# Attention scores of the second block computed in 32x64 tensor-engine tiles in two ordered groups, with the context's normalisation and two bias products moved

## The chip, the cores and the metric

The kernel runs on one core of one Trainium2 chip, in float32. A core has a matrix engine (TensorE, PE in the rows; its weight loads are PEld), a vector engine (VectorE, DVE), a scalar engine (ScalarE, ACT), GpSimd (POOL) and a queue engine (SyncE, SP) that issues DMAs. The metric is the device time in microseconds (us) of one launch, as the median of several runs.

## What is computed

Two transformer blocks run one after the other over 16 sequences of 64 tokens with 128 features, 16 heads of 8 dimensions. Each has self-attention, cross-attention to a context of 64 tokens, and a feed-forward network. Cut to what matters:

```python
x = x0_block(x, cond, ctx)        # first block: rotary embedding on q and k
# second block
x_norm = ln(x) * (1 + scale_a) + shift_a
q, k, v = split(x_norm @ W_qkv + b_qkv)
x = x + gate_a * (softmax(q k^T * scale) v @ W_proj + b_proj)
q_c = ln(x) @ W_qc + b_qc
k_c, v_c = split(ln(ctx) @ W_kvc + b_kvc)
x = x + (softmax(q_c k_c^T * scale) v_c @ W_cproj + b_cproj)
x_norm2 = ln(x) * (1 + scale_m) + shift_m
x = x + gate_m * (gelu(x_norm2 @ W_mlp1 + b_mlp1) @ W_mlp2 + b_mlp2)
```

The gates gate_a and gate_m depend on the sequence alone, and ln(ctx) depends on nothing that the kernel computes.

## The kernel before

Two sequences of 64 tokens make a pair and fill 128 partitions; there are eight pairs. The work is a list of 48 items, `g = 8 * kind + pair`, for the kinds SELF0, CROSS0, FFN0, SELF1, CROSS1, FFN1 (items 0-7, 8-15, and so on up to 40-47). The ROPE kinds are SELF0 and CROSS0, the first block's attention. Each engine runs its own program, a loop `for t in steps()`, and in step `t` it does stage n of item `t - n`. The order inside a step is written by hand in those loops, and semaphores tie the engines together.

For an attention item g the stages are: statistics on DVE in step g-2 and `rstd` (a power on POOL) with `z`, the normalised input, in step g-1; the transpose `T_ps` (L901) on PE and the modulated copy `xnT` on ACT in step g; the projections into `QK_ps` on PE, their copies with bias `qkT` (L541) and the values `VM` (L557) on ACT in step g+1; in step g+2 `spread_q` on POOL (L424) and `scores` on PE. `spread_q` multiplies q with a mask, so that `QM` holds for each of 8 heads a copy of q in which the other heads' rows are zero; 64 rows of the array (8 heads) are contracted against 512 columns (8 heads of 64 queries), in four 64x64 tiles for the two halves of the heads and the two sequences. Step g+3: `column_maxima` (mk, L745, over 128x1024) and `join_maxima` (mx, L755) on DVE, then SP's DMA of mx into `flat`. Step g+4: PE subtracts the maxima in the score banks (`take_maxima`, L984), ACT takes exponentials P (L579), and PE multiplies them with the values (`weigh_values`, 32 small products in 32-column tiles, O_ps from VM and P). Step g+5: `rden` and `o` on DVE, `turn_output` on PE (L1013), `copy_output` oT on ACT (L588). Step g+6: `block_output`, the gate product `gy` (L811) for SELF1 and FFN1, and the residual sum `x` (L821).

`ST_ps` has two score buffers, so `scores` of an item waits for the exponentials of the item two before it. `weigh_values` waits for the copy oT of the item before it, since both use O_ps. A feed-forward item has two products of 8 matrix instructions each and no scores.

In steps in which an item g+1 or g+2 is of kind CROSS1 (steps 30 to 39), DVE's `statistics` and `normalise` also do the context's pair: one more instruction of each of four kinds, and POOL one more power. `add_bias` on POOL (L451, L455) adds the output bias to x, for gated kinds first multiplied with the gate. `gate_rep` holds the gates on all partitions and comes by way of DRAM, in `spread_gates`, after step 20 (`DIT_STEP`).

## Time and profile before

| | us |
|---|---|
| median of 3 runs | 189.35 (189.24 to 190.22) |
| the profiled execution, its own time | 189.45 |
| its span in the trace | 187.6 |
| PE busy | 168.4 (90%) |
| DVE busy | 153.0 (82%) |
| ACT busy | 125.4 (67%) |
| POOL busy | 122.5 (65%) |

The granted TensorE clock is full throughout. All five programs walk the same steps, so a time per step can be read off from any instruction that occurs once in each. Shares of busy time say little here: in the attention steps several engines are near their limit, and the start times in the timeline tell which of them is waited for.

### The profile page before, as it was taken

The numbers are of one execution on the slowest core, as the hardware profiler recorded it, in microseconds if no ns is written. First come the engines' busy times: TensorE is split into PE (matmuls) and PEld (weight loads), VectorE is DVE, ScalarE is ACT, GpSimd is POOL, SyncE is SP. The second block draws the span as 40 slices with busy tenths as digits, with TensorE's granted clock in tenths as the row PEclk, the third lists the DMA queues.
The fourth block names the chain that finished last, engine by engine and source line by source line (L and its number), as shares of the span: only waits on it lengthen the run. The fifth ranks groups of instructions, "written<-read, shape, count | busy, mean of one in ns | idle before, by whom it ended". The sixth has DMA issues, their size and how long they took to land. (4 is left out here: it accounts for less than half of the span.)

```text
span 187.6 us, 8038 instructions
## 1 busy us (share of the span) xinstructions
PE 168.4 (90%) x3038; PEld 119.0 (63%) x3038; DVE 153.0 (82%) x501; ACT 125.4 (67%) x361; POOL 122.5 (65%) x196
## 2 busy tenths in 40 slices
PE   6999988999989998899999798986799999898994
PEld 2575655666655564679996455654566656577993
DVE  5479989999999999887626979999999998968533
ACT  3746966776566455476888778666667778469861
POOL 4457566668876876324439979997688877834720
PEclk9999999999999999999999999999999999999999
DMA  4996000000000000000900000000000000000101
GB/s 111 372 402 216 5 5 5 7 2 7 5 7 7 5 5 2 9 5 11 211 8 0 5 4 9 5 7 5 2 7 5 2 5 10 5 7 0 31 28 56
DMA packets 8749, 7.51 MB, mean 40 GB/s; under 512 B 2916, under 2 KB 7432, under 8 KB 8712
## 3 DMA queue, kind: packets, MB, share of 16 engines
q1 hardware_dynamic: 8240, 6.90, 12.4%
q8 instruction: 24, 0.39, 0.9%
q10 hardware_dynamic: 472, 0.11, 0.5%
q14 instruction: 13, 0.11, 0.2%
HBM read 6.21 MB, written 0.54 MB: 36 GB/s over the span
## 5 line engine op out<-in xcount | busy, mean ns | idle before, releaser
L424 POOL TENSOR_TENSOR QM<-qkT,const 128x512 f32<-128x512 f32 x64 | 65.8, 1049 | 30.3 <-DVE qkT L737 17.6
L579 ACT ACTIVATE P<-ST_ps 128x1024 f32<-128x1024 f32 x32 | 32.8, 1025 | 39.3 <-PE ST_ps L984 39.3
L433 POOL TENSOR_TENSOR rstd<-var,minus_half 128x1 f32<-128x1 f32 x56 | 30.9, 557 | 22.2 <-DVE var L701 22.2
L745 DVE TRANSPOSE_TENSOR_REDUCE mk<-ST_ps 128x32 f32<-128x1024 f32 x32 | 40.0, 1249 | 1.7 <-PE ST_ps L866 1.1
L866 PE MATMUL QK_ps<-xnT,w 128*128 128x128 f32 x224 | 32.6, 281 | 0.6 <-ACT hT L600 0.5
L984 PE MATMUL ST_ps<-flat,negsel 128*128 128x512 f32 x64 | 23.4, 447 | 7.6 <-DMA flat<-mx 7.2
L866 PEld LDWEIGHTS QK_ps<-xnT,w 128*128 128x128 f32 x224 | 29.0, 196 | 1.5 <-issue 1.2
L866 PE MATMUL ST_ps<-QM,qkT 64*64 64x512 f32 x192 | 26.9, 614 | 1.1 <-ACT P L579 1.0
L866 PEld LDWEIGHTS O_ps<-VM,P 128*32 128x32 f32 x1536 | 15.4, 110 | 18.4 <-issue 18.3
L522 ACT ACTIVATE xnT<-T_ps,mod_shift,mod_scale 128x64 f32<-128x64 f32 x72 | 25.3, 408 | 1.2 <-PE T_ps L901 0.6
L713 DVE TENSOR_SCALAR z<-x,mv,rstd 128x128 f32<-128x128 f32 x34 | 13.1, 385 | 7.3 <-POOL rstd L433 6.4
L866 PE MATMUL O_ps<-VM,P 128*32 128x18 f32 x1536 | 17.7, 187 | 0.3 <-ACT oT L588 0.3
L984 PEld LDWEIGHTS ST_ps<-flat,negsel 128*128 128x128 f32 x64 | 9.5, 188 | 11.0 <-DMA flat<-mx 10.6
L755 DVE TENSOR_TENSOR mx<-mk 32x32 fp32r<-32x32 f32 x64 | 14.5, 226 | 2.0
L557 ACT ACTIVATE VM<-QK_ps 64x64 f32<-64x64 f32 x64 | 14.3, 223 | 0.6
L901 PE MATMUL T_ps<-const,z 128*128 128x128 f32 x56 | 14.6, 283 | 0.0
L695 DVE BATCH_NORM_STATS2 stats<-x 128x6 f32<-128x128 f32 x48 | 13.6, 284 | 0.8 <-DMA x<-in_x 0.8
L866 PE MATMUL VY_ps<-w,oT 128*128 128x128 f32 x64 | 12.4, 275 | 0.0
L1013 PE MATMUL O_ps<-const,o 128*128 128x128 f32 x32 | 9.5, 298 | 3.0 <-DVE o L777 3.0
L901 PEld LDWEIGHTS T_ps<-const,z 128*128 128x128 f32 x56 | 7.9, 141 | 6.1 <-DVE z L713 1.8
L600 ACT ACTIVATE hT<-QK_ps,vec 128x128 f32<-128x128 f32 x32 | 9.2, 369 | 2.8 <-PE QK_ps L866 2.8
L866 PEld LDWEIGHTS VY_ps<-w,oT 128*128 128x128 f32 x64 | 9.7, 192 | 1.8
(87 smaller groups left out, 292.5 us busy)
## 6 DMA issues: line engine op xcount, KB each, us to landing
w<-in_w SPq DMA_DIRECT2D x2, 512.0 KB, 7.7
gate_rep<-gate_rows SPq DMA_DIRECT2D x2, 512.0 KB, 6.1
ctxT<-in_ctxT SPq DMA_DIRECT2D x1, 512.0 KB, 6.4
w<-in_w SPq DMA_DIRECT2D x2, 256.0 KB, 7.4
ctx<-in_ctx SPq DMA_DIRECT2D x1, 512.0 KB, 10.1
flat<-mx SPq DMA_DIRECT2D x32, 8.0 KB
out_x<-x SPq DMA_DIRECT2D x8, 64.0 KB, 1.5
w<-in_w SPq DMA_DIRECT2D x1, 448.0 KB, 5.7
```

What stands on the lines that cost most here:

```text
L424: nc.gpsimd.tensor_tensor(QM[:, a % 3, b], q, hp_mask, ALU.mult).then_inc(qm_ready, 1)
L433: nc.gpsimd.tensor_tensor(rstd[:, g % 2, i:i + 1], var[:, g % 2, i:i + 1], minus_half[:], ALU.pow).then_inc(rstd_done, 1)
L522: i = nc.scalar.activation(xnT[:, g % 3, 0, b], T_ps[:, S * b:S * b + S], ACT.Identity, scale=mod_scale[:, k, 2 * p + b:2 * p + b + 1], bi ...
L557: i = nc.scalar.activation(VM[at:at + 64, m % 4, b, :, VC * h2:VC * h2 + HD], value_tile(g)[64 * b:64 * b + 64, 64 * h2:64 * h2 + 64].rear ...
L579: nc.scalar.activation(P[:, a % 2].rearrange("p b h s -> p (b h s)"), ST_ps[:, 1024 * (a % 2):1024 * (a % 2) + 1024], ACT.Exp, scale=SCALE ...
L695: nc.vector.bn_stats(stats[:, g % 2, i], src[:, p]).then_inc(stats_done, 1)
L713: nc.vector.tensor_scalar(z[:, g % 2, i], src[:, p], mv[:, g % 2, i, 0:1], rstd[:, g % 2, i:i + 1], ALU.subtract, ALU.mult).then_inc(z_rea ...
L745: nc.vector.tensor_reduce(mk[:, a % 2], ST_ps[:, 1024 * (a % 2):1024 * (a % 2) + 1024].rearrange("p (j q) -> p q j", q=32), AX.X, ALU.max, ...
L755: nc.vector.tensor_tensor(mx[32 * c:32 * c + 32, a % 2], mk[64 * c:64 * c + 32, a % 2], mk[64 * c + 32:64 * c + 64, a % 2], ALU.max).then_ ...
L866: return nc.tensor.matmul(out, lhsT, rhs, start=first, stop=last)
L901: mm = nc.tensor.transpose(T_ps[:, 128 * i:128 * i + 128], z[:, g % 2, i], ident)
L984: i = nc.tensor.matmul(ST_ps[:, at:at + 512], negsel[:, b], flat[:, a % 2], start=False, stop=True, skip_group_check=True)
```

## The change

There are five edits. (1) In SELF1 and CROSS1, `scores` runs in two groups of four products, each with 32 rows (4 heads) against 256 columns; the second group (`half` 1) waits for the first (`s_half_done`) and writes the other 256 columns of the same banks. The first group stands ahead of `turn_output`, the second behind it. (2) `QM` is built for 4 heads instead of 8, so each mask product is 128x256. (3) The context's statistics, powers and normalised values for all pairs are computed in steps 21 to 26. (4) The output bias times the gate is computed once in `set_gates` (on 16 rows) and spread with the gates, in four DMAs of 512 KB instead of two. (5) ACT adds the bias of q and k ahead of `copy_output`, and POOL waits for q's copy alone. Beside these, `statistics(28)` stands one step later on DVE, and POOL's mask product of item 26 waits for the maxima of item 24.

```diff
+CONTEXT_STEP = 21
+CONTEXT_STATISTICS = {CONTEXT_STEP + n: (2 * n, 2 * n + 2) for n in range(4)}
...
+    c[p, C_HQ + (p // HD) % 4] = 1.0
...
-                sp.wait_ge(rows_ready, 1)
-                sp.dma_start(gate_d[:], gate[:]).then_inc(gate_stored, 16)
+                sp.wait_ge(rows_ready, 2)
+                sp.dma_start(gate_d[:], gate[:].rearrange("p m n d -> p (m n d)")).then_inc(gate_stored, 16)
                 sp.wait_ge(gate_stored, 16)
...
+                for m in range(2):
+                    for b in range(2):
+                        sp.dma_start(gate_rep[64 * b:64 * b + 64, m].rearrange("p q n d -> p q (n d)"),
...
+                if g == SELF1 * PAIRS + 2:
+                    wait(pool, mx_ready, 2 * (a - 1))
...
-                    wait(pool, qk_copied, plain_index(g) + 1)
+                    wait(pool, q_copied, plain_index(g) + 1)
+                mask, heads = (hp_mask, 8) if kind(g) in ROPE else (quarter_mask, 4)
                 for b in range(2):
-                    q = qkT[:, a % 3, 0, b, :].unsqueeze(1).broadcast_to([128, 8, S])
-                    nc.gpsimd.tensor_tensor(QM[:, a % 3, b], q, hp_mask, ALU.mult).then_inc(qm_ready, 1)
+                    q = qkT[:, a % 3, 0, b, :].unsqueeze(1).broadcast_to([128, heads, S])
+                    nc.gpsimd.tensor_tensor(QM[:, a % 3, b, 0:heads], q, mask, ALU.mult).then_inc(qm_ready, 1)
...
+            def invert_context_deviations():
+
+                pool.wait_ge(ctx_var_done, 1)
+                nc.gpsimd.tensor_tensor(ctx_rstd[:], ctx_var[:], minus_half[:].broadcast_to([128, PAIRS]), ALU.pow).then_inc(ctx_rstd_done, 1)
...
-                    nc.gpsimd.tensor_tensor(gated_bias[:, m % 2], gate_rep[:, p, 0 if kind(g) == SELF1 else 1], bias,
-                                            ALU.mult).then_inc(bias_gated, 1)
-                    pool.wait_ge(bias_gated, m + 1)
-                    bias = gated_bias[:, m % 2]
...
                 if valid(t) and not modulated_by_vector(t):
                     modulate(t)
+                if attn(t - 1) and kind(t - 1) not in ROPE:
+                    add_qk_bias(t - 1)
                 if attn(t - 5) and not copied_by_vector(t - 5):
                     copy_output(t - 5)
-                if attn(t - 1) and kind(t - 1) not in ROPE:
-                    add_qk_bias(t - 1)
...
+                dve.wait_ge(rows_ready, 1)
+                dve.wait_ge(loaded["out_bias"], 16)
+                nc.vector.tensor_tensor(gate[:, :, 1], gate[:, :, 0], out_bias[:], ALU.mult).then_inc(rows_ready, 1)
...
+                if t == CONTEXT_STEP + 5:
+                    normalise_context(4, 8)
+                if t == SELF1 * PAIRS + 3:
+                    statistics(t + 1)
                 if valid(t + 1) and not scaled(t + 1):
                     normalise(t + 1)
...
-                if valid(t + 2):
+                if valid(t + 2) and t != SELF1 * PAIRS + 2:
                     statistics(t + 2)
...
+                if t in CONTEXT_STATISTICS:
+                    context_statistics(*CONTEXT_STATISTICS[t])
+                if t == CONTEXT_STEP + 3:
+                    context_deviations()
+                if t == CONTEXT_STEP + 4:
+                    normalise_context(0, 4)
...
+                if kind(g) not in ROPE:
+                    for half in halves:
+                        if half:
+                            wait(pe, s_half_done, plain_index(g) + 1)
+                        for b in range(2):
+                            wait(pe, qm_ready, 2 * a + b + 1)
+                            at = 1024 * (a % 2) + 512 * b + 256 * half
+                            for h2 in range(2):
+                                row, to = 64 * h2 + 32 * half, 64 * half_of(h2, b)
+                                i = nc.tensor.matmul(ST_ps[to:to + 64, at:at + 256], keys[row:row + 32, b],
+                                                     QM[row:row + 32, a % 3, b, 0:4].rearrange("p h s -> p (h s)"),
+                                                     start=half == 0, stop=True, skip_group_check=True)
+                    i.then_inc(s_done if 1 in halves else s_half_done, 1)
+                    return
...
                 if attn(t - 1):
                     project(t - 1)
+                if attn(t - 2) and kind(t - 2) not in ROPE:
+                    scores(t - 2, (0,))
                 if attn(t - 5):
                     turn_output(t - 5)
...
                 if attn(t - 2):
-                    scores(t - 2)
+                    scores(t - 2, (0, 1) if kind(t - 2) in ROPE else (1,))
```

On PE, in a step of SELF1 (here step 31), the kernel before has the projections, the turned output and then the scores in one run. [waits ...] names the semaphores.

```order
L866 MATMUL QK_ps<-w,xnT 128x128
L1013 MATMUL O_ps<-const,o 128x128 [waits o_divided]
L866 MATMUL ST_ps<-QM,qkT 64x512 [waits qm_ready,p_ready]
L866 MATMUL ST_ps<-QM,qkT 64x512
L866 MATMUL ST_ps<-QM,qkT 64x512 [waits qm_ready]
L866 MATMUL ST_ps<-QM,qkT 64x512
L866 MATMUL O_ps<-VM,P 32x18 [waits o_ready,v_ready,p_ready]
```

The changed kernel, in the same step:

```order
L906 MATMUL QK_ps<-w,xnT 128x128
L1017 MATMUL ST_ps<-QM,qkT 64x256 [waits qm_ready,p_ready]
L1017 MATMUL ST_ps<-QM,qkT 64x256
L1017 MATMUL ST_ps<-QM,qkT 64x256 [waits qm_ready]
L1017 MATMUL ST_ps<-QM,qkT 64x256
L1068 MATMUL O_ps<-const,o 128x128 [waits o_divided]
L1017 MATMUL ST_ps<-QM,qkT 64x256 [waits qm_ready,s_half_done,p_ready]
L1017 MATMUL ST_ps<-QM,qkT 64x256
L1017 MATMUL ST_ps<-QM,qkT 64x256 [waits qm_ready]
L1017 MATMUL ST_ps<-QM,qkT 64x256
L906 MATMUL O_ps<-VM,P 32x18 [waits o_ready,v_ready,p_ready]
```

The turned output now stands between two groups of scores, and a wait for the first group ahead of the second.

On DVE, at the first maxima of SELF1 (steps 26 and 27), the kernel before has the statistics of item 28 between `z` of item 27 and the maxima mk of item 24:

```order
L713 TENSOR_SCALAR z<-x,mv,rstd 128x128 [waits rstd_done,t_done]
L695 BN_STATS stats<-x 128x6 [waits z_ready,x_ready]
L698 BN_AGGR mv<-stats 128x2 [waits stats_done]
L701 TENSOR_SCALAR var<-mv 128x1 [waits mv_done]
L745 TENSOR_REDUCE mk<-ST_ps 128x32 [waits mx_ready,s_done]
L755 TENSOR_TENSOR mx<-mk 32x32 [waits flat_ready_0,max_done]
```

The changed kernel there:

```order
L743 TENSOR_SCALAR ctx_z<-ctx,ctx_mv,ctx_rstd 128x128 [waits ctx_rstd_done]
L743 TENSOR_SCALAR ctx_z<-ctx,ctx_mv,ctx_rstd 128x128 x3
L722 TENSOR_SCALAR z<-x,mv,rstd 128x128 [waits rstd_done,t_done]
L775 TENSOR_REDUCE mk<-ST_ps 128x32 [waits mx_ready,s_done]
L785 TENSOR_TENSOR mx<-mk 32x32 [waits flat_ready_0,max_done]
L785 TENSOR_TENSOR mx<-mk 32x32
L851 TENSOR_TENSOR x<-x,VY_ps 128x128 [waits biased,y_done]
L709 BN_STATS stats<-x 128x6 [waits z_ready,x_ready]
```

The maxima now follow `z` at once, four context normalisations stand ahead of it, and the statistics of item 28 come behind the residual sum.

## Rows read from the trace of the kernel before

**Rows 1.** Timeline, DVE, one step with context work, steps 35 to 36

```profile
139.83 1.25 DVE L745 TRANSPOSE_TENSOR_REDUCE mk<-ST_ps 128x32 f32<-128x1024 f32 x1
...
141.58 0.40 DVE L755 TENSOR_TENSOR mx<-mk 32x32 fp32r<-32x32 f32 x2
...
142.60 0.34 DVE L713 TENSOR_SCALAR z<-x,mv,rstd 128x128 f32<-128x128 f32 x1
...
142.86 0.34 DVE L713 TENSOR_SCALAR z<-ctx,mv,rstd 128x128 f32<-128x128 f32 x1
...
143.92 1.25 DVE L745 TRANSPOSE_TENSOR_REDUCE mk<-ST_ps 128x32 f32<-128x1024 f32 x1
```

**Rows 2.** Timeline, DVE, step 40, without context work

```profile
157.86 0.40 DVE L713 TENSOR_SCALAR z<-x,mv,rstd 128x128 f32<-128x128 f32 x1
...
158.79 1.25 DVE L745 TRANSPOSE_TENSOR_REDUCE mk<-ST_ps 128x32 f32<-128x1024 f32 x1
```

**Rows 3.** Timeline, PE and ACT, step 36 of the same stretch as rows 1

```profile
141.40 0.39 PE L866 MATMUL QK_ps<-w,xnT 128*128 128x128 f32 x2
...
141.62 0.31 PE L1013 MATMUL O_ps<-const,o 128*128 128x128 f32 x1
...
141.86 1.09 PE L866 MATMUL ST_ps<-QM,qkT 64*64 64x512 f32 x8
141.97 0.37 ACT L588 ACTIVATE oT<-O_ps,vec 128x128 f32<-128x128 f32 x1
...
142.88 0.74 PE L866 MATMUL O_ps<-VM,P 128*32 128x18 f32 x64
...
144.02 0.73 PE L984 MATMUL ST_ps<-flat,negsel 128*128 128x512 f32 x2 [0.40 <-DMA flat<-mx]
```

**Rows 4.** Timeline, PE, steps 28 to 29 and the first step without scores

```profile
107.76 1.09 PE L866 MATMUL ST_ps<-QM,qkT 64*64 64x512 f32 x8
...
109.44 0.73 PE L984 MATMUL ST_ps<-flat,negsel 128*128 128x512 f32 x2
...
111.29 1.09 PE L866 MATMUL ST_ps<-QM,qkT 64*64 64x512 f32 x8 [0.22 <-ACT P L579]
...
163.37 0.72 PE L984 MATMUL ST_ps<-flat,negsel 128*128 128x512 f32 x2 [0.22 <-DMA flat<-mx]
```

**Rows 5.** Timeline, POOL and DVE, step 32, a mask product beside a context normalisation

```profile
124.71 2.05 POOL L424 TENSOR_TENSOR QM<-qkT,const 128x512 f32<-128x512 f32 x2
124.75 1.08 DVE L713 TENSOR_SCALAR z<-ctx,mv,rstd 128x128 f32<-128x128 f32 x1
```

**Rows 6.** Groups of instructions with shapes apart: POOL's products and the context's z

```profile
L424 POOL TENSOR_TENSOR QM<-qkT,const 128x512 f32<-128x512 f32 x64 | 65.8, 1049 | 30.3 <-DVE qkT L737 17.6 <-PE ST_ps L866 7.1 <-ACT qkT L541 5.5
...
L451 POOL TENSOR_TENSOR gated_bias<-gate_rep,bias_rep 128x128 f32<-128x128 f32 x16 | 7.4, 460 | 0.5 <-POOL x L455 0.5
...
L713 DVE TENSOR_SCALAR z<-ctx,mv,rstd 128x128 f32<-128x128 f32 x8 | 4.2, 523 | 0.0
```

**Rows 7.** Timeline, PE and DVE, steps 26 to 28, the first scores of SELF1

```profile
99.49 1.24 PE L866 MATMUL ST_ps<-QM,qkT 64*64 64x512 f32 x8 [0.17 <-issue]
...
100.21 0.40 DVE L713 TENSOR_SCALAR z<-x,mv,rstd 128x128 f32<-128x128 f32 x1 [4.14 <-POOL rstd L433]
...
101.14 1.25 DVE L745 TRANSPOSE_TENSOR_REDUCE mk<-ST_ps 128x32 f32<-128x1024 f32 x1
...
102.42 0.90 DVE L755 TENSOR_TENSOR mx<-mk 32x32 fp32r<-32x32 f32 x2
...
105.43 0.73 PE L984 MATMUL ST_ps<-flat,negsel 128*128 128x512 f32 x2 [1.23 <-DMA flat<-mx]
```

**Rows 8.** Timeline, DVE and PE, steps 23 to 24, in FFN0

```profile
90.52 0.40 DVE L713 TENSOR_SCALAR z<-x,mv,rstd 128x128 f32<-128x128 f32 x1 [0.59 <-POOL rstd L433]
...
92.41 0.27 PE L901 MATMUL T_ps<-const,z 128*128 128x128 f32 x1
```

**Rows 9.** The page's DMA issues: KB of each, us from issue to landing

```profile
gate_rep<-gate_rows SPq DMA_DIRECT2D x2, 512.0 KB, 6.1
```

More of the change, by code:

```diff
@@ L699, in statistics @@
[L699 to L702 removed]
+                wait(dve, z_ready, g - 1)
+                nc.vector.bn_stats(stats[:, g % 2], x[:, p]).then_inc(stats_done, 1)
+                dve.wait_ge(stats_done, g + 1)
+                nc.vector.bn_aggr(mv[:, g % 2], stats[:, g % 2]).then_inc(mv_done, 1)
@@ L949, in project_context, with scores @@
                 i.then_inc(ctx_v_done, 1)
-            def scores(g):
+            def scores(g, halves=(0, 1)):
                 a = attention_index(g)
```

145 lines of the change are left out of this document (79 added, 66 removed).

## The prediction

> **What bounds the kernel now.** I read the timeline first and used start times, since all engines walk the same steps. As the mark of a step I take the start of the first maxima product (L984). It stands at 109.44 in step 29 and at 163.37 in step 42, the first step without scores [rows 4]. The 13 steps between, all with scores of the second block, take 53.93 us, 4.15 each. Before them lie 109.44 us and behind them 24.2 us of a span of 187.6.
>
> Three things can set such a step. DVE: its maxima (mk) start at 139.83 and again at 143.92, so a step with context work takes 4.09 [rows 1], and in it the matrix engine stands idle for 0.40 us waiting for the maxima's DMA [rows 3]. So in steps 31 to 39 DVE is the bound, and PE waits. PE with the exponentials: the scores follow the mark by 1.85, because they wait for P [rows 4], and the next mark can follow the scores by 1.68 [rows 4], so 3.53 is PE's own shortest step. The loop through both score buffers: mark to scores 1.85, scores 1.02 (141.86 to 142.88) [rows 3], about 0.07 to mk, mk to mx 1.75 [rows 1], mx to the next mark but one 2.44 [rows 1, 3]. That is 7.1 for two steps, 3.57 for one.
>
> DVE also loses time to POOL. The context's z took 1.08 us where it started 0.04 behind a mask product, and ended as that product (1.05 of the 2.05 for two) ended [rows 5]; undisturbed it takes 0.34 [rows 1], and the mean over eight is 0.52 [rows 6].
>
> **Context work out of the attention steps.** From z to the next mk DVE takes 1.32 with the context's four instructions (142.60 to 143.92) [rows 1] and 0.93 without (157.86 to 158.79) [rows 2]. So DVE's step falls from 4.09 to 3.70. The long waits as in rows 5 go too, since a mask product no longer meets a second z. The work reappears in steps 21 to 26. There each of four steps gets two statistics and two aggregations. I estimate 0.75 us by the 0.27-us kind of instruction, bounded by 0.4 (twice the difference of 0.39 less the z) and 1.1. What hides it is the distance from z to its transpose: z of item 24 starts at 90.52 and its transpose at 92.41, 0.4 of which is the z itself, so 1.5 us are free [rows 8]. DVE's delay adds up over the four steps to about 1 us, so I cost it at nothing; at the upper end it would cost 0.5. The eight context normalisations fall into the 4.14 us in which DVE waits for rstd [rows 7].
>
> **Mask products half as wide.** A POOL product of 128x512 takes 1.049 and one of 128x128 0.460 [rows 6]; on the line between them 128x256 takes 0.66, so two take 1.3 instead of 2.1. In the steady steps nobody waits for POOL: scores start later than the product by a good step. What it is worth there is that a DVE instruction caught behind it loses at most 0.66 instead of 1.05.
>
> That DVE and POOL exclude each other is how the Trainium skill puts it too (SBUF — State Buffer, Who interferes with whom: whoever starts first holds the shared port pair for its whole instruction). By that rule, the trace agrees in rows 5.
>
> **Gated bias and the gates.** 16 POOL products of 0.46 go [rows 6], all of them beside other work. The added gate product on DVE in step 20 costs some 0.4 us at a place where DVE then waits for PE. The DMAs double from 1 MB to 2 MB; one such pair lands in 6.1 us [rows 9]. They are issued near 88, the first pair (which SELF1 needs) lands near 94.5, and its first reader is POOL near 99. The second pair lands by about 101, ahead of the first flat DMA near 102. Cost nothing; if the queue ran slower, up to 1 us.
>
> **The scores in two groups.** Here the change costs. A full group of eight instruction records takes 1.02 [rows 3]. Two records of 128 columns take 0.22 (141.40 to 141.62) [rows 3], so one pass over 512 columns takes 0.44 and the two passes 0.88; four tiles run at once (serially it would be 3.5), and 0.14 is left for start and drain. A half group streams 256 columns twice, 0.44, and pays the 0.14 again: 0.58. The trace has no 32-row tile; the bounds are 0.51 (exactly half of 1.02) and 1.02 (no faster than now). I take 0.58, built from the nearest rows.
>
> The order matters more. Before, turn_output (0.24 to the scores [rows 3]) lay in the time in which PE waits for P anyway. Now the first group stands ahead of it and takes up that wait, and turn_output comes behind P. The step becomes: mark to first group 1.85, group 0.58, turned output 0.24, group 0.58, scores' end to the next mark 0.66 (1.68 less 1.02) [rows 4]. Sum 3.91. The wait for s_half_done is covered by the turned output. Behind the second group are queued the value products and the next maxima product, and ACT's exponentials wait for those. The two-step loop becomes 1.85 + 1.40 + 0.07 + 1.75 + 2.44 = 7.51, 3.76 a step. DVE needs 3.70. So **PE becomes the bound at 3.91**, above what a step without context work costs now (111.29 less 107.76, 3.53 [rows 4]) and below the 4.09 and more of the context steps.
>
> 13 steps of 3.91 are 50.8 instead of 53.9: **-3.1 us**.
>
> ACT's new order delays the copy oT: it can start 0.35 behind the turned output and takes 0.37 [rows 3], so it ends about 0.72 + 1.85 + 0.58 = 3.15 behind the mark, and the value products want it at 3.25. It is covered by 0.1 us. If that cover is gone by 0.2, each step costs 0.1 more.
>
> **The entry into SELF1.** Before, POOL's 2.04 us of mask products hold back rstd, z starts at 100.21 only, statistics follow, and mk starts at 101.14 though its scores ended about 100.6; then mx takes 0.90 in place of 0.40 behind a mask product, and PE waits 1.23 for the DMA [rows 7]. After: the first scores end near 100.5 (two groups back to back, 1.25), mk starts at 100.6, mx at 101.9 and undisturbed, the mark of step 28 at 101.9 + 2.44 = 104.3, 1.1 earlier. Of that some is given back by step 29: the statistics of item 28 now lie between these maxima and the next ones, which I get at 106.2 for mx, so the mark of step 29 comes at 108.7 instead of 109.44: **-0.7 us** (bounds 0 and -1.2).
>
> The tail of 24.2 us has no scores and no context work; FFN1 there waits for PE and ACT, and POOL's missing product saves nothing. 0.
>
> **Sum.** -3.1 - 0.7 = -3.8 of the profiled execution's 189.45 gives 185.65; the median lies 0.1 lower than that execution, so I say 185.6.
>
> **Rivals.** (A) The half group costs more. The break-even is where 13 steps of 2.75 + 2h equal 53.93 + 0.7, which is h = 0.73: above it the kernel is slower. With h = 1.02 the step is 4.79, 62.3 in all, and the time 197.1. Such an h would come if two row tiles that write one bank took turns: two tiles at a time, 4 x 0.22 + 0.14 = 1.02. Against it speaks that the present four tiles are just such pairs, and they end in 1.02 where turns would need 1.9 [rows 3]. What speaks for some excess is that the change adds two more switches of tile shape a step. I give h above 0.73 a chance of 0.13.
>
> The Trainium skill has this rule (PSUM — Partial Sum Buffer, PSUM bank collisions raise a hardware error): row tiles may not access one bank at the same time. By that rule one would expect turns; the trace speaks against it for disjoint partitions. For the two halves, which share partitions, the change orders them itself.
>
> (B) PE is not the bound, because the groups are short or overlap what surrounds them: then the loop and DVE remain, 3.70 to 3.76. 13 x 3.73 is 48.5, with the entry -6.1, time 183.2. It needs h of 0.50 or less. Chance 0.15.
>
> (C) A middle course: oT comes too late, or switches of shape cost 0.1 each, so that a step takes 4.05 to 4.2 and the entry gives nothing; 13 x 4.12 is 53.6, time 189.0, and 187.5 where the entry gain holds in part. Chance 0.17, about half of it within 0.5% of now.
>
> **How the numbers follow.** The forecast (steps of 3.8 to 4.05, 184 to 187.4) gets 0.55, B 0.15, A 0.13, C 0.17. The likeliest is 185.6. The range of 8 in 10 takes in the forecast, most of B and most of C: 183.3 to 189.0. A change below 0.5% (0.95 us, 188.4 to 190.3) can hardly be measured. Faster by more: 0.55 + 0.15 + 0.08 = 0.78; the same 0.10; slower 0.12.
>
> **What would show it.** In the new trace: marks 3.9 apart in steps 29 to 42, with PE's wait for flat gone and its waits for P before the first group; each group 0.58 from its start to what follows; DVE idle for some 0.2 a step ahead of mk, released by the scores; mask products of 0.66; mk of item 24 near 100.6 and mark 28 near 104.3; marks in FFN0 unmoved. Wrong would be: groups above 0.73, marks below 3.8, PE waiting for oT ahead of the value products, or a slower FFN0.

## The result, and the profile after

The changed kernel takes 188.81 us (median of 20 runs, 187.70 to 189.38) against 189.31 us before in the same comparison. The ratio is 0.9957, with a 95% interval of 0.9944 to 0.9970: a gain of 0.5 us where 3.8 were forecast. A ratio here is taken over a kernel's fast runs, those within 1.5% of its fastest. The profiled execution took 188.07 us, with a span of 185.9, against 189.45 and 187.6.

The page of the changed kernel, its parts on the span, on the busy time of each engine, on the DMA queues and on DMA issues:

```profile
span 185.9 us, 8294 instructions
...
PE 170.1 (91%) x3166; PEld 121.5 (65%) x3166; DVE 150.7 (81%) x495; ACT 125.9 (68%) x361; POOL 98.5 (53%) x173
...
q8 instruction: 25, 0.41, 0.9%
...
gate_rep<-gate_rows SPq DMA_DIRECT2D x4, 512.0 KB, 9.2
```

POOL lost 24 us of work (122.5 to 98.5) and DVE 2.3. PE, which was the busiest already, gained 1.7. So the change relieves the other engines and loads the one that was busiest.

The two steps that answer to [rows 3], in the timeline of PE (columns: start, duration, both in us, engine, line, operation, out<-in, tile or shape, count, and in brackets the idle time before it and what ended it):

```profile
137.39 0.73 PE L1039 MATMUL ST_ps<-flat,negsel 128*128 128x512 f32 x2
...
138.85 0.39 PE L906 MATMUL QK_ps<-w,xnT 128*128 128x128 f32 x2
139.24 0.66 PE L1017 MATMUL ST_ps<-QM,qkT 32*64 32x256 f32 x8
139.83 0.33 PE L1068 MATMUL O_ps<-const,o 128*128 128x128 f32 x1
140.19 0.66 PE L1017 MATMUL ST_ps<-QM,qkT 32*64 32x256 f32 x8
140.78 0.74 PE L906 MATMUL O_ps<-VM,P 128*32 128x18 f32 x64
141.45 0.73 PE L1039 MATMUL ST_ps<-flat,negsel 128*128 128x512 f32 x2
...
143.29 0.66 PE L1017 MATMUL ST_ps<-QM,qkT 32*64 32x256 f32 x8
143.88 0.33 PE L1068 MATMUL O_ps<-const,o 128*128 128x128 f32 x1
144.14 0.66 PE L1017 MATMUL ST_ps<-QM,qkT 32*64 32x256 f32 x8
144.76 0.73 PE L906 MATMUL O_ps<-VM,P 128*32 128x18 f32 x64
145.42 0.74 PE L1039 MATMUL ST_ps<-flat,negsel 128*128 128x512 f32 x2
```

From mark to mark there are 4.06 us and then 3.97. No row waits for `flat` any more: PE sets these steps. Taken apart, the first is 1.85 to the first group, 0.59 to the turned output, 0.36 to the second group, 0.59 to the value products and 0.67 to the next mark. The second is 1.84, 0.59, 0.26, 0.62 and 0.66. The part that alternates by more than 0.03 is the turned output's (0.36 and 0.26). The weight loads show how (the same timeline for PEld, same columns):

```profile
139.24 0.21 PEld L1017 LDWEIGHTS ST_ps<-QM,qkT 32*64 32x64 f32 x8 [0.19 <-ACT P L597]
139.83 0.14 PEld L1068 LDWEIGHTS O_ps<-const,o 128*128 128x128 f32 x1 [0.39 <-issue]
140.16 0.24 PEld L1017 LDWEIGHTS ST_ps<-QM,qkT 32*64 32x64 f32 x8 [0.19 <-issue]
...
144.14 0.21 PEld L1017 LDWEIGHTS ST_ps<-QM,qkT 32*64 32x64 f32 x8
```

The first group starts when P is there, as the forecast said. The second starts after 0.19 of "issue" in the first step, in which PE waits for nothing that the profile shows, and without it in the next. In the program, `scores` issues its waits again for the second group: three in every item (one for P, two for the mask products), and in every second item a fourth, for the feed-forward's copies. A run without them is below.

VectorE beside it, and the mask product on POOL (timeline of each, same columns). They answer to [rows 1] and [rows 5]. The first two rows are of step 31, the others of steps 36 and 37:

```profile
119.55 0.34 DVE L722 TENSOR_SCALAR z<-x,mv,rstd 128x128 f32<-128x128 f32 x1
...
120.75 1.25 DVE L775 TRANSPOSE_TENSOR_REDUCE mk<-ST_ps 128x32 f32<-128x1024 f32 x1 [0.25 <-PE ST_ps L1017]
...
139.92 0.64 DVE L722 TENSOR_SCALAR z<-x,mv,rstd 128x128 f32<-128x128 f32 x1
...
141.09 1.25 DVE L775 TRANSPOSE_TENSOR_REDUCE mk<-ST_ps 128x32 f32<-128x1024 f32 x1
...
143.86 0.75 DVE L722 TENSOR_SCALAR z<-x,mv,rstd 128x128 f32<-128x128 f32 x1
...
145.14 1.25 DVE L775 TRANSPOSE_TENSOR_REDUCE mk<-ST_ps 128x32 f32<-128x1024 f32 x1
```

```profile
139.86 1.19 POOL L440 TENSOR_TENSOR QM<-qkT,const 128x256 f32<-128x256 f32 x2 [1.51 <-ACT qkT L560]
```

In step 36 the normalisation z starts 0.06 behind a mask product and takes 0.64 instead of 0.34; in step 37 it takes 0.75. There the maxima are 3.93 and 4.05 behind the ones before and wait for nothing, so DVE has no slack. That holds for three steps only (35 to 37). In the other ten of the 13 steps from mark 29 on, z takes 0.34 and the maxima wait 0.25 to 0.74 us for the scores, 4.7 us in all. Two mask products take 1.18 to 1.19, about 0.6 each.

The entry into SELF1, which answers to [rows 7] (timelines of PE and of DVE, same columns):

```profile
99.36 0.66 PE L1017 MATMUL ST_ps<-QM,qkT 32*64 32x256 f32 x8 [0.18 <-issue]
100.30 0.66 PE L1017 MATMUL ST_ps<-QM,qkT 32*64 32x256 f32 x8 [0.28 <-PE ST_ps L1017]
...
104.73 0.73 PE L1039 MATMUL ST_ps<-flat,negsel 128*128 128x512 f32 x2 [0.41 <-DMA flat<-mx]
```

```profile
101.02 1.25 DVE L775 TRANSPOSE_TENSOR_REDUCE mk<-ST_ps 128x32 f32<-128x1024 f32 x1 [1.66 <-PE ST_ps L1017]
```

Here the groups stand back to back, since there is no turned output yet. The second starts 0.94 behind the first, 0.28 of it idle for the first group's own notice. DVE is free early, as intended, and waits 1.66 for these scores. Mark 28 is 0.70 earlier than before, mark 29 (109.31) only 0.13. No wait for `flat` stands ahead of mark 29: between the two marks PE works through the products of step 28, with two more groups 0.94 apart, and comes to the mark no earlier.

**Where the time went, profiled execution against forecast.** The forecast of 185.65 against 188.07 leaves 2.4. The 13 steps from mark 29 to mark 42 (109.31 to 161.49) took 52.18, not 50.8: 1.4. The entry gave 0.13, not 0.7: 0.6. Behind mark 42 the span has 24.4 us, not 24.2: 0.2. Outside the span lie 2.17 us, not 1.85: 0.3 (2.5 by rounding). The median lies 0.7 above this execution: over the 20 runs the median span is 186.3, and the time outside the span 2.4, ranging from 1.75 to 2.96. In the kernel before it was 1.76 to 1.88 in every run that was made beside the experiments.

### The profile page after: what moved, and what is told of

Its sections match the earlier page's. It is cut to its first block, busy times and chain, and to the rows that moved or that the text cites. A ratio compares the mean times of both kernels' runs of the same rounds, so it can differ in the third digit from the quotient of the medians.

```text
span 185.9 us, 8294 instructions
## 1 busy us (share of the span) xinstructions
PE 170.1 (91%) x3166; PEld 121.5 (65%) x3166; DVE 150.7 (81%) x495; ACT 125.9 (68%) x361; POOL 98.5 (53%) x173
## 4 chain that ended last, share of the span: by engine, by line
PE 53%; DVE 20%; issue 14%; DMA 7%; ACT 4%; SPq 1%; DVEq 0%; ACTq 0%
PE ST_ps L1017 10%; PE O_ps L906 10%; PE QK_ps L906 8%; PE ST_ps L1039 7%; PE ST_ps L906 7%; PE VY_ps L906 6%; DVE mk L775 4%; DMA ctxT<-in_ctxT 3%; DMA flat<-mx 3%; DVE turned L756 3%; ACT P L597 3%; DVE mx L785 2%; PE O_ps L1068 2%; DVE stats L709 2%; PE T_ps L939 2%
## 5 line engine op out<-in xcount | busy, mean ns | idle before, releaser
L440 POOL TENSOR_TENSOR QM<-qkT,const 128x512 f32<-128x512 f32 (+1 forms) x64 | 51.7, 830 | 44.4 <-ACT qkT L560 25.0
L446 POOL TENSOR_TENSOR rstd<-var,minus_half 128x1 f32<-128x1 f32 x48 | 26.5, 551 | 28.7 <-DVE var L713 28.7
L906 PE MATMUL QK_ps<-xnT,w 128*128 128x128 f32 x224 | 32.0, 277 | 0.6 <-ACT hT L618 0.5
L906 PEld LDWEIGHTS QK_ps<-xnT,w 128*128 128x128 f32 x224 | 28.2, 192 | 1.3 <-issue 0.9
L1017 PE MATMUL ST_ps<-QM,qkT 32*64 32x256 f32 x256 | 21.1, 398 | 2.7 <-ACT P L597 1.1
L939 PE MATMUL T_ps<-const,z 128*128 128x128 f32 x48 | 13.5, 282 | 0.7 <-ACT xnT L541 0.7
L785 DVE TENSOR_TENSOR mx<-mk 32x32 fp32r<-32x32 f32 x64 | 12.1, 189 | 2.0
L1017 PEld LDWEIGHTS ST_ps<-QM,qkT 32*64 32x64 f32 x256 | 6.9, 129 | 8.7 <-ACT P L597 3.9
L560 ACT ACTIVATE qkT<-QK_ps,vec 128x128 f32<-128x128 f32 x32 | 10.1, 377 | 1.4 <-PE QK_ps L906 1.4
```

What stands on the lines that cost most here:

```text
L440: nc.gpsimd.tensor_tensor(QM[:, a % 3, b, 0:heads], q, mask, ALU.mult).then_inc(qm_ready, 1)
L446: nc.gpsimd.tensor_tensor(rstd[:, g % 2:g % 2 + 1], var[:, g % 2:g % 2 + 1], minus_half[:], ALU.pow).then_inc(rstd_done, 1)
L785: nc.vector.tensor_tensor(mx[32 * c:32 * c + 32, a % 2], mk[64 * c:64 * c + 32, a % 2], mk[64 * c + 32:64 * c + 64, a % 2], ALU.max).then_ ...
L906: return nc.tensor.matmul(out, lhsT, rhs, start=first, stop=last)
L939: mm = nc.tensor.transpose(T_ps[:, 0:128], z[:, g % 2], ident)
L1017: i = nc.tensor.matmul(ST_ps[to:to + 64, at:at + 256], keys[row:row + 32, b], QM[row:row + 32, a % 3, b, 0:4].rearrange("p h s -> p (h s)" ...
```

## The experiments

The kernel before was run beside each, with medians of 189.28 to 189.37. "Rest" means a run's time less its span.

### One full group of scores

The changed kernel with the scores as they were before, in one group of 64x64 tiles with full mask products; the other edits stay.

```diff
-                mask, heads = (hp_mask, 8) if kind(g) in ROPE else (quarter_mask, 4)
+                mask, heads = hp_mask, 8
...
-                if kind(g) not in ROPE:
+                if False:
...
-                if attn(t - 2) and kind(t - 2) not in ROPE:
-                    scores(t - 2, (0,))
```

> The changed kernel with its scores of the second block put back into one group of four 64x64 products of 512 columns behind the turned output, and the mask products 128x512 again; all else as changed. The output is the same. Theory (PE's two groups set the changed kernel's step of 4.01 us): PE's own step falls to 1.85 + 1.02 + 0.67 = 3.54, so DVE sets it. DVE needs 3.70 if no mask product catches its z; in the changed kernel z starts 0.06 us behind a mask product and takes 0.64 instead of 0.34, so with a product of 1.05 us I expect z near 1.1 and steps of 4.2 where that meeting happens (eight steps with a gate product) and 3.6 elsewhere: 13 steps of about 51, time 187.5 to 189. Rival (the meeting does not happen at the new speed, or costs little): 13 steps of 3.65, 47.5, time near 184.

190.83 us, ratio 1.0081 (1.0046 to 1.0117), rest 1.8: above the 187.5 to 189 expected, and slower than before. Most of the 13 steps took 3.5 to 4.5 us, but two took 6.75 and 5.18. The long one, in the timelines of DVE, POOL and PE (same columns):

```profile
135.53 2.04 DVE L785 TENSOR_TENSOR mx<-mk 32x32 fp32r<-32x32 f32 x2
```

```profile
135.48 2.04 POOL L440 TENSOR_TENSOR QM<-qkT,const 128x512 f32<-128x512 f32 x2 [0.51 <-ACT qkT L560]
```

```profile
139.77 1.22 PE L1039 MATMUL ST_ps<-flat,negsel 128*128 128x512 f32 x2 [2.19 <-DMA flat<-mx]
```

The joined maxima, 0.40 us of work, started 0.05 behind the mask products and took 2.04, as long as both; PE then waited 2.19 for them. This is the exclusion of [rows 5], on an operation that sits on the critical loop. So with the other edits DVE's short instructions fall beside the mask products, and the half-wide products keep that cheaper. What the split itself costs PE needs a kernel without such collisions.

### The two groups alone, on the kernel before

```diff
+                mask, heads = (hp_mask, 8) if kind(g) in ROPE else (quarter_mask, 4)
...
+                if attn(t - 2) and kind(t - 2) not in ROPE:
+                    scores(t - 2, (0,))
...
-                    scores(t - 2)
+                    scores(t - 2, (0, 1) if kind(t - 2) in ROPE else (1,))
```

> The kernel before with the scores in two ordered groups of 32x64 tiles and 128x256 mask products, and nothing else; the context work stays in steps 30 to 39, ACT's order too. Theory: PE's step is 3.96 to 4.06 everywhere, DVE's 4.09 in the context steps; the long stops of 1 us in steps 32 and 33 shrink with the shorter mask product. 13 steps of 4.1 are 53.3 against 53.9, and the entry loses 0.5: time within 0.7 us of before, 188.8 to 190. Rival (halving the mask product is what saved time, by ending the stops between POOL and DVE): 186.5 to 188.

190.49 us, ratio 1.0062 (1.0040 to 1.0084), span 187.5 to 188.4, rest 2.4 to 2.95. Steps 30 to 39, with the context's work in them, took 3.96 to 4.53; the long 5.31 and 4.83 of before are gone, but the short steps (3.56 to 3.83) are now 3.98 to 4.05. The split alone makes the kernel 1.2 us slower, 0.4 of it inside the span (median 187.9 against 187.5), the rest outside. Neither the 188.8 to 190 expected nor the rival's gain came.

### The second group without its repeated waits

The second group of the changed kernel issues again the waits for P, for the feed-forward's copies and for the mask products, which the first has passed. Here they are issued once.

```diff
-                wait(pe, p_ready, a - 1)
-                if a % 2 == 0:
+                if 0 in halves:
+                    wait(pe, p_ready, a - 1)
+                if a % 2 == 0 and 0 in halves:
...
-                            wait(pe, qm_ready, 2 * a + b + 1)
+                            if not half:
+                                wait(pe, qm_ready, 2 * a + b + 1)
```

> The changed kernel without the waits in front of the second group that the first group has already made (P, gelu, masks); only the wait for the first group stays. In the changed kernel the second group starts 0.26 us behind the turned output in one step and 0.36 in the next, in turn, and the steps are 3.97 and 4.06. Theory (the repeated waits are what PE's queue spends the difference on, since an even item has one more of them): all steps 3.97 or less, 13 steps shorter by 0.6 us, time lower by 0.6. Rival (the order of score buffers or the wait for the first group causes the alternation): unchanged 3.97 and 4.06.

187.45 us, ratio 0.9894 (0.9872 to 0.9917), span 185.7, rest 1.8. All 13 steps from mark 29 on are 3.96 to 3.99. The turned output of the step shown above, in PE's timeline:

```profile
139.78 0.33 PE L1070 MATMUL O_ps<-const,o 128*128 128x128 f32 x1
140.04 0.66 PE L1019 MATMUL ST_ps<-QM,qkT 32*64 32x256 f32 x8
...
143.76 0.33 PE L1070 MATMUL O_ps<-const,o 128*128 128x128 f32 x1
144.02 0.66 PE L1019 MATMUL ST_ps<-QM,qkT 32*64 32x256 f32 x8
```

It is 0.26 now, where it was 0.36, and in the next step 0.26 as before. So three repeated waits cost nothing that shows here, and the fourth, which only every second item has, costs 0.1 us, though all of them are satisfied long since. The steps then take 3.97. In the medians this removes 0.6 us of span and, beyond it, 0.6 us of rest.

### The turned output ahead of both groups

```diff
-                if attn(t - 2) and kind(t - 2) not in ROPE:
-                    scores(t - 2, (0,))
                 if attn(t - 5):
                     turn_output(t - 5)
+                if attn(t - 2) and kind(t - 2) not in ROPE:
+                    scores(t - 2, (0,))
```

> The changed kernel with the turned output placed ahead of both score groups, not between them. Theory: the two groups do not overlap and their second start is held by a wait, so that two groups back to back cost 1.53 us (0.94 from start to start and 0.59 for the last) as at items 24 to 26 of the changed kernel, rather than the 0.59 + 0.24 to 0.36 + 0.59 = 1.42 to 1.54 with the turned output between. A step is then 1.85 + 1.53 + 0.26 for the turned output + 0.67 = 4.1 to 4.3, the span 187 to 190. Rival, that the wait for the first half's notice is short when it stands behind nothing (the 1.25 us for both groups that the prediction assumed): step 3.9 to 4.0 and a span no longer than that of the changed kernel (186). The entry into SELF1 moves in neither.

188.77 us, ratio 0.9963 (0.9947 to 0.9979): the same as the changed kernel, with steps of 3.9 to 4.13. The rest was 1.75 to 1.91 in seven of its twelve runs and 2.47 to 2.83 in the other five. In PE's timeline:

```profile
139.46 0.66 PE L1017 MATMUL ST_ps<-QM,qkT 32*64 32x256 f32 x8
140.41 0.66 PE L1017 MATMUL ST_ps<-QM,qkT 32*64 32x256 f32 x8 [0.29 <-PE ST_ps L1017]
```

The turned output is back in the wait for P, where it costs nothing, and the groups lie 0.95 apart instead. From the first group's start to the value products there are 1.54 us both ways. The distance of two ordered groups is thus set by the notice between them, 0.35 behind the first one's 0.6, and the turned output merely fills it. The expected 4.1 to 4.3 a step counted the turned output twice: it had been in the 1.85 before. The rival's step of 3.9 to 4.0 came nearer, but not by its reason, since its 1.25 for the pair did not show.

### 64 rows, still in two groups

```diff
-                                row, to = 64 * h2 + 32 * half, 64 * half_of(h2, b)
+                                row, to = 64 * h2, 64 * half_of(h2, b)
...
-                                                     QM[row:row + 32, a % 3, b, 0:4].rearrange("p h s -> p (h s)"),
+                                                     QM[row:row + 64, a % 3, b, 4 * half:4 * half + 4].rearrange("p h s -> p (h s)"),
```

> The changed kernel with 64-row tiles again, mask products of full width, and still two ordered groups, each of 256 columns. It tells the row size of the tiles from the ordering of the groups. Theory: the time of a group follows from its columns and its fixed cost, not from whether its tiles have 32 or 64 rows, so group 1 to the turned output stays 0.59 and a step that DVE does not hold is 3.97 to 4.06. The full-width mask products (1.05 us each) are back, so some steps are of 4.4 us or more, as with one full group (where two steps took 6.75 and 5.18): span 188 to 191, time 190 to 192. Rival (32-row tiles are slower or faster by themselves): group 1 to the turned output differs from 0.59 by over 0.05, in steps that are not held.

194.1 us, ratio 1.0243 (1.0188 to 1.0297), above what was expected: the full-width mask products brought three long steps (6.57, 6.52, 5.39), in two of them by the mechanism of the first experiment (the joined maxima took 1.83 and 2.00 beside them, and PE waited 2.20 and 2.34). The question it was built for is answered by its undisturbed steps, in PE's timeline:

```profile
138.12 0.66 PE L1017 MATMUL ST_ps<-QM,qkT 64*64 64x256 f32 x8
138.72 0.33 PE L1068 MATMUL O_ps<-const,o 128*128 128x128 f32 x1
```

0.60 from the group to the turned output, against 0.59. So tiles of 32 rows cost what tiles of 64 rows cost. The same 256 columns, in the same two ordered groups, take the same time.

### The context's normalisation back in its steps

The changed kernel, with statistics, power and normalisation of the context in steps 30 to 39 as before.

```diff
+                if cross:
+                    nc.vector.bn_stats(ctx_stats[:, p], ctx[:, p]).then_inc(ctx_stats_done, 1)
...
+                if kind(g) == CROSS1:
+                    p = g % PAIRS
+                    dve.wait_ge(ctx_rstd_done, p + 1)
+                    nc.vector.tensor_scalar(ctx_z[:, p], ctx[:, p], ctx_mv[:, p, 0:1], ctx_rstd[:, p:p + 1],
...
-                if t in CONTEXT_STATISTICS:
-                    context_statistics(*CONTEXT_STATISTICS[t])
```

> The changed kernel with the context's normalisation back in the steps of CROSS1, one more instruction of each kind per pair on DVE and one more power on POOL, as before the change; two score groups and all else as changed. Theory: DVE's own step rises by 0.39 to 4.09 and with z caught behind a mask product to 4.4; nine or ten steps longer by 0.1 to 0.4: time higher than the changed kernel by 1 to 3 us, above before. Rival (PE alone sets the step, the context work is hidden): the same as the changed kernel within 0.5 us.

191.67 us, ratio 1.0117 (1.0087 to 1.0147): 2.9 us slower than the changed kernel, with steps up to 5.14. The longest and what stands just ahead of it, in the timelines of DVE and PE:

```profile
128.25 0.64 DVE L735 TENSOR_SCALAR z<-x,mv,rstd 128x128 f32<-128x128 f32 x1
128.81 0.65 DVE L740 TENSOR_SCALAR ctx_z<-ctx,ctx_mv,ctx_rstd 128x128 f32<-128x128 f32 x1
...
131.94 0.81 DVE L803 TENSOR_TENSOR mx<-mk 32x32 fp32r<-32x32 f32 x2
...
134.77 0.73 PE L1049 MATMUL ST_ps<-flat,negsel 128*128 128x512 f32 x2 [1.02 <-DMA flat<-mx]
```

Both normalisations and then the joined maxima meet mask products, half-wide as they are, and PE waits 1.02 us for the maxima. So this edit carries the gain of the change, and more than all of it.

### Mask products behind the normalisation

The full-width kernel of the first experiment with one wait more, so that a mask product never starts ahead of the step's z.

```diff
                 wait(pool, s_done, a - 2)
+                if g > SELF1 * PAIRS + 2 and kind(g) not in ROPE:
+                    wait(pool, z_ready, g + 3)
```

> The kernel with one full-width score group and full mask products (190.83 us, two steps of 6.75 and 5.18 us), with one wait more: GpSimd's mask products of an item start only when VectorE's normalisation of the step is done, so that the normalisation never starts beside one. Theory (those steps are long because the normalisation is stopped behind a mask product and the maxima come after it): steps of 3.6 to 4.0 us throughout, span 182 to 185, time 184 to 187, below both kernels. Rival (GpSimd's two mask products of 2.1 us then come too late for the scores): steps of 4.2 to 4.6 us, span 189 to 192.

185.22 us, ratio 0.9770 (0.9739 to 0.9800), span 182.7 to 184.3, rest 1.8. The steps of 6.75 and 5.18 are gone (3.81 and 3.79 there), and the 13 steps are 3.53 to 4.33. Four of them, of 3.96 to 4.15, have a wait that the halves had hidden. PE's timeline in the one from 113.81 to 117.78:

```profile
117.12 0.73 PE L908 MATMUL O_ps<-VM,P 128*32 128x18 f32 x64 [0.37 <-ACT oT L608]
```

oT comes late; edit (5) puts the biases of q and k ahead of it, and the next run takes that back.

### The same, with oT copied first

```diff
-                if attn(t - 1) and kind(t - 1) not in ROPE:
-                    add_qk_bias(t - 1)
                 if attn(t - 5) and not copied_by_vector(t - 5):
                     copy_output(t - 5)
+                if attn(t - 1) and kind(t - 1) not in ROPE:
+                    add_qk_bias(t - 1)
```

> The full-width kernel whose mask products wait for the normalisation (185.22 us, span 182.7 to 184.3), with the order on ScalarE taken back: the previous item's output is copied to oT ahead of the q and k biases. In that kernel TensorE waits 0.37 us for oT in each step of 3.97 us. Theory: the wait is the cost of that order at full width; with oT first those steps fall to 3.6 to 3.7, five or six of them, span 181 to 183, time 183 to 184.5. Rival: the mask products (from 112.47, 0.1 us after the k bias at the earliest) come 0.35 us later and with them the scores; then the steps stay 3.9 to 4.1 and the span 183 to 185.

183.82 us, ratio 0.9714 (0.9696 to 0.9731), span 181.7 to 182.5: the fastest kernel of this study, 5.0 us below the changed one. PE's timeline:

```profile
134.93 0.73 PE L1041 MATMUL ST_ps<-flat,negsel 128*128 128x512 f32 x2
...
136.61 0.27 PE L1070 MATMUL O_ps<-const,o 128*128 128x128 f32 x1
136.81 1.09 PE L908 MATMUL ST_ps<-QM,qkT 64*64 64x512 f32 x8
137.83 0.74 PE L908 MATMUL O_ps<-VM,P 128*32 128x18 f32 x64
138.95 0.73 PE L1041 MATMUL ST_ps<-flat,negsel 128*128 128x512 f32 x2 [0.38 <-DMA flat<-mx]
```

Against it the price of the split can be read. From mark to scores there are 1.88 (the turned output inside it), scores to value products 1.02, and 0.74 to the next mark once the 0.38 for `flat` are taken off: 3.64. With two groups it is 1.85 + 1.54 (or 1.47) + 0.67: 4.06 (or 3.97). Over the 13 steps from mark 29 on, this kernel took 48.21 us (3.71 a step) and the changed one 52.18 (4.01). So the split costs 0.3 us a step. It also buys something, narrower mask products, but here an ordering wait on POOL does their work: in these 13 steps z takes 0.34 to 0.40 throughout. The two kernels differ in that wait and in ScalarE's order as well; the order is tested in the changed kernel below, the wait was not. PE's rows show no idle time in the changed kernel's steps 30 to 40, so I would expect nothing of it there.

### Only that wait, on the kernel before

```diff
                 wait(pool, s_done, a - 2)
+                if g > SELF1 * PAIRS + 2 and kind(g) not in ROPE:
+                    wait(pool, z_ready, norms_before(g + 3))
```

> The kernel before with nothing changed but one wait: the mask products of SELF1 and CROSS1 start behind the step's normalisations. Theory that the long steps of before (4.5, 5.31, 4.83 in items 32 to 35) are normalisations stopped by the mask products: they fall to 4.1 or less and the span from 187.5 to 184 to 186, the time to 186 to 188. Rival that GpSimd, which there has two powers and two shifts more in each context step, becomes the bound once it waits: no gain or slower, 189 to 192.

189.33 us, ratio 1.0002 (0.9990 to 1.0013): nothing. The 5.31 and 4.83 became 4.54 and 4.43, but the 4.08s of before became 4.2 to 4.4. DVE's timeline in steps 32 to 34:

```profile
124.53 0.55 DVE L715 TENSOR_SCALAR z<-x,mv,rstd 128x128 f32<-128x128 f32 x1
...
126.06 1.25 DVE L747 TRANSPOSE_TENSOR_REDUCE mk<-ST_ps 128x32 f32<-128x1024 f32 x1
...
129.03 0.55 DVE L715 TENSOR_SCALAR z<-x,mv,rstd 128x128 f32<-128x128 f32 x1
...
130.56 1.25 DVE L747 TRANSPOSE_TENSOR_REDUCE mk<-ST_ps 128x32 f32<-128x1024 f32 x1
```

The maxima are 4.50 apart with no idle time, so DVE is full. z now starts with POOL's sum for the output bias (both at 124.53) and takes 0.55. The theory that the stops alone made these steps long falls. The wait gained only in the kernel where the context's work was out of these steps.

### The gated bias back on POOL

```diff
+                    nc.gpsimd.tensor_tensor(gated_bias[:, n_gated % 2], gate_rep[:, m, p, 0], bias_rep[:, BIASES[kind(g)]],
+                                            ALU.mult).then_inc(bias_gated, 1)
+                    pool.wait_ge(bias_gated, n_gated + 1)
+                    bias = gated_bias[:, n_gated % 2]
```

> The changed kernel with the product of gate and output bias back on GpSimd, one 128x128 product (about 0.46 us) more per item of SELF1 and FFN1; the four gate transfers stay. Theory of the prediction (this part is worth nothing, since TensorE bounds these steps and GpSimd has 1 us idle in each): span 185.9 to 186.9 as in the changed kernel. Rival: the longer GpSimd queue delays the mask products into the next normalisation, and the entry or steps 29 to 34 grow; span 187 to 190.

189.28 us, ratio 0.9984 (0.9968 to 1.0000), span 186.65 in the median against 186.3 of the changed kernel. The steps are unchanged, at 3.97 and 4.06. In the profiles the whole difference is in the entry: mark 29 stands at 110.12 against 109.31. There POOL goes from item to item without a pause, and item 26's mask products start at 105.48 instead of 104.70. The rival's mechanism is right for the entry and wrong for the steps.

### oT copied first, in the changed kernel

```diff
-                if attn(t - 1) and kind(t - 1) not in ROPE:
-                    add_qk_bias(t - 1)
                 if attn(t - 5) and not copied_by_vector(t - 5):
                     copy_output(t - 5)
+                if attn(t - 1) and kind(t - 1) not in ROPE:
+                    add_qk_bias(t - 1)
```

> The changed kernel with the order on ScalarE taken back (oT ahead of the q and k biases). Theory: with two groups TensorE reaches the second group 0.3 us after oT is done, so the order costs and gives nothing on that side; the mask products start about 0.3 us later, which the narrow product (0.6 us each) has room for; span 185.5 to 186.9. Rival: mask products 0.3 us later meet the next normalisation and DVE, as busy as TensorE, becomes the bound: steps over 4.1, span over 187.

188.92 us, ratio 0.9978 (0.9960 to 0.9995), median span 186.55. The order on ScalarE, worth 1.4 us at full width (185.22 to 183.82), makes no difference that can be told here.

### A longer program: 28 and 12 instructions

This starts from the kernel without the repeated waits (187.45 us, span 185.7, rest 1.8), and adds to it:

```diff
             raise_clock(2)
+            for _ in range(14):
+                matmul(ST_ps[:, 1536:1544], warm[:, 0:128], warm[:, 0:8])
```

> The changed kernel without the second group's repeated waits (187.45 us, span 185.7, 1.75 us outside the span) plus 14 tiny matmuls of 8 columns at the very start, where TensorE waits for other engines: its program is 28 instructions longer and its work is the same. Theory of the longer program (one more fetch of instructions after the last instruction, costing 0.6 us outside the span): the span stays 185.7 within 0.2, the rest rises from 1.75 to 2.4 and the time to 188.0 to 188.2; the trace shows one more instruction fetch after the last instruction. Rival (the 0.6 us hangs on the waits themselves or on chance): rest 1.75, time 187.45.

Six of the twelve runs took 189.7 to 190.4; the ratio of 1.0030 (1.0012 to 1.0049) is theirs, and leaves out the other six, of 193.3 to 194.7. The span was 187.3 to 188.7, not 185.7: the tiny matmuls were not harmless. Two windows of 3 us near the start, columns busy time of PE, PEld, DVE, ACT and POOL with counts, granted clock, DMA share, GB/s:

```profile
6.00:9.00 3.00, 3.00 (x24) 3.00 (x24) 0.10 (x1) 1.12 (x1) 0.94 (x5) 0.83 1.07 388
9.00:12.00 3.00, 3.00 (x12) 1.81 (x12) 1.06 (x6) 1.70 (x5) 0.81 (x2) 0.60 1.04 399
```

Without them both windows have a granted clock of 1.00. It fell to 0.83 and 0.60, and everything behind came 1.5 later, to the last residual sum; the steps are as without them. From the start of that sum to the end of the span there are 3.0 us, where all fourteen other profiles have 2.2 to 2.3. The rest stayed at 1.8 in nine of twelve runs. The last fetch of instructions (the 26th) came at 185.5, inside this longer end. That is against a program's length as such, but fitted the idea that it matters whether the last fetch comes behind the last instruction. So, with the changed kernel and `range(6)` beside its third clock-raising product:

> The changed kernel plus 6 tiny matmuls of 8 columns at its very start, which lengthen TensorE's program by 12 instructions and leave its work as it is. In every profile of the study with 1.75 to 1.85 us outside the span, the last fetch of instructions came before the last instruction; in those with 2.17 to 2.72 us it came 1.3 to 1.9 us after it (187.2 against 185.9 in the changed kernel). Theory that the time outside the span hangs on that late fetch: twelve instructions more bring it forward, to before the span's end, and the rest falls from a median of 2.4 to 1.8, while the span is 185.9 to 188 (the tiny matmuls take some time at the start). Rival (the 0.6 us hangs on something else that the two ordered groups bring): the rest stays 2.0 to 3.0 with a median of 2.4.

189.45 us, ratio 1.0012 (0.9990 to 1.0035). In ten of twelve runs the rest was 1.76 to 1.96, but their spans were 187.3 or more. The two others, the profiled one among them, had a span of 186.3 and a rest of 2.64, and in the profiled one the last fetch came at 188.2, behind the end, where I had it ahead. What stands: in all fifteen profiles of this case (both kernels and thirteen experiments) a fetch behind the last instruction goes with a rest of 2.17 to 2.94, and its absence with 1.76 to 1.85. What does not stand: that the fetch causes the 0.6 us, and that moving it would gain them. Where the fetch fell into the end of the span, as in the longer program, the span's end was 0.7 longer instead. The cause stays open.

## Why the prediction was wrong

The time of 188.81 lies inside the stated range, near its upper end, but of the forecast gain of 3.8 us only 0.5 came. Three terms of the sum were mis-sized: the step (3.91, measured 4.01), the entry (-0.7, measured -0.1), and the time outside the span, which had no term of its own (1.85 carried over, 2.4 in the median). None of the signs that the prediction names for being wrong appeared.

**The direction and the bound were right.** The steps are bound by PE, marks are 3.97 to 4.07 apart, the waits for `flat` are gone from them, and FFN0 did not move (the transpose of item 25 at 94.36 against 94.49). The half group was forecast at 0.58 and measured 0.59. Rival A, in which two row tiles that write one bank take turns, fell with the 0.59, and the run with 64 rows gave 0.60. The Trainium skill (PSUM — Partial Sum Buffer, PSUM bank collisions raise a hardware error) states that different row tiles cannot access one bank at the same time. It also says that the hardware does not arbitrate or stall, so the turns were my inference; the times of 0.59 and 0.60 show none.

**The step sum of 3.91: 4.01.** The term "turned output 0.24" was mis-sized. It is 0.26 and 0.36 in turn, because the second group repeats its waits and in every second item has a fourth. I had called the ordering wait covered, which it is, and had put the others at nothing. The run without them shows 3.97, so they make 0.04 to 0.05 of the mean miss of 0.10. The turned output by itself adds 0.02, and the first group, the second group (0.59 and 0.62) and the way to the next mark the rest. That is 1.4 us in 13 steps.

**The entry of -0.7: -0.1.** The step that failed is "two groups back to back, 1.25". They take 1.54: the cover that the turned output gives in the later steps is not there for the first items, and a group behind a notice starts 0.35 after the one before it ends. I had named the cover, but not the place without it. mk of item 24 came at 101.02, not 100.6, and mark 28 at 104.73, not 104.3. The forecast then let mark 29 follow mx of item 25 (106.2, measured 106.64). It follows PE instead, which meets the uncovered pair once more in step 28.

**Gated bias "cost nothing": about 0.3 to 0.5 us gained.** With the product back on POOL, the span is 0.35 longer in the median and the time 0.47: POOL has no slack in the entry. The gates' transfers took 9.2 instead of 6.1 us and nobody waited.

**DVE at 3.70, idle 0.2 a step: right in ten steps of 13.** From mark 29 to mark 35 the maxima are 3.96 to 4.09 apart with 0.25 to 0.67 of waiting in each, which leaves 3.71 to 3.72 in five of these steps. In steps 35 to 37 z meets a mask product, takes 0.64 to 0.75, and DVE does not wait. It cost nothing that shows, since PE has no idle time there either. The mask product of 0.66 measured 0.6.

**Time outside the span: a term without a reason.** I took it over from before, at 1.85. It is 2.4 in the median: 0.6 us of the miss with no instruction to show for it.

**The median** lay 0.1 below the profiled execution before, and 0.7 above it after.

Nearest to what happened in time is rival C, a middle course with steps of 4.05 to 4.2 and no gain at the entry, 187.5 to 189.0, which had 0.17. The mean step of 4.01 still lies in the forecast's own 3.8 to 4.05. Rival C's reasons were a late oT and costly switches of shape. Neither showed; a repeated wait and the notice between the groups took their place, so rival C came near by luck. What I should have done is to weigh the split against the same program without it. Its cost lies on PE, which it makes the bound, and the gain that remained came from the context's edit. With that edit, one full group, the wait on POOL and oT first, a step took 3.71.

By the Trainium skill (SBUF — State Buffer, Who interferes with whom) whoever of DVE and POOL issues first holds the shared ports for its whole instruction, and a DVE instruction with two inputs in SBUF meets POOL's reads. The trace agrees, with a sharper case than [rows 5]: 0.40 us of joined maxima, which read two such inputs, took 2.04. I used the rule to price what a wider mask product costs a normalisation, 1.05 at the most. I did not use it to ask which instruction the product will meet once everything is moved, and for the kernel with full groups this decides between 185.2 and 190.8 us.

## What to carry to other kernels

Splitting a matrix group to make another engine's work smaller puts the whole cost on PE's queue: the fixed part of each group, the notice between them, and here 0.1 us for a fourth repeated wait, though it had long been satisfied. Issue a wait once for all that follows it. Where VectorE and GpSimd block each other, look first for an order in which they don't meet. One wait took 5.6 us off the full-width kernel (190.83 to 185.22), and the same wait was worth nothing in the kernel before, where VectorE was full: remove the load first, then order what is left.

## What was not expected of the hardware

- Two ordered groups lie 0.94 to 0.95 us from start to start, where one of them runs for 0.59 to 0.60: a notice from PE to itself costs 0.35 us (0.28 by the idle time in its row, which gives the first group 0.66).
- Groups with 32-row and 64-row tiles of the same 256 columns take the same time, 0.59 and 0.60 us.
- With fourteen tiny matmuls in its first microseconds a kernel had a granted clock of 0.83 and 0.60 from 6 to 12 us, means between the two levels of 1.2 and 2.4 GHz, where it was 1.00 without them. Mark 28 then came 1.55 us later.
- Four repeated, long-satisfied waits ahead of a group cost PE's queue 0.1 us more than three, and three no more than none (0.36, 0.26 and 0.26 us from the turned output to the group).
- Two kernels with spans of 185.9 and 185.7 us in their profiles differ by 1.4 us in the median of their times. About half of it is span; the rest lies outside.
